# A linear-attention stage with two input buffers, extra TensorE products and new issue orders

### What is the reference?

```
xx = shift(x) - x
lora = tanh((x + xx * maa_x) @ maa_w1)          # five groups of 32
m = einsum('btfd,fdc->fbtc', lora, maa_w2)      # mw, mk, mv, mr, mg
xf = x + xx * (maa_f + m_f)                     # for f in w, k, v, r, g
r, k, v = xr @ Wr, xk @ Wk, xv @ Wv
g = tanh(xg @ gate_w1) @ gate_w2
wdec = exp(-exp(time_decay + tanh(xw @ decay_w1) @ decay_w2))
y = wkv6(r, k, v, wdec, u)                      # S = w*S + k v^T, y = r (S + u k v^T)
out = groupnorm_per_head(y) * g @ Wo
x = layernorm(x + out)                          # then router logits, softmax
```

### Which lines change?

- `xT`, the transposed input of a sequence, gets two buffers; a load waits for the last reader of the sequence two before instead of one before. `ysq`, the squares of y, is no buffer of its own any more and lies in `yn`.
- SyncE's order in a round goes from load xT, store, load xtok, stack to load xT, stack, load xtok, store.
- A new piece W of TensorE writes two 128x512 products of constants (fp32r, `w2s` by `w2s`) into the next free FB bank; nobody reads them. Six pieces W stand in a round, all before the products k0 and k1.
- The orders of TensorE, ScalarE and VectorE are new. On TensorE the two lora products (L) stand before the last third of the round instead of at its end; on VectorE `pre` (P) stands right behind the mix of v, before x is added to it.

```diff
-AHEAD = {"L": 2, "P": 2, "F": 1, "B": 0, "T": -1, "K": 2, "I": 2, "X": 0, "S": -1}
+AHEAD = {"L": 2, "P": 2, "F": 1, "B": 0, "T": -1, "K": 2, "I": 2, "X": 0, "S": -1, "W": 0}
-    "pe": "FBFBFFBFFBTFTBFTFBTFFBFFBFBBTBTBTLTLF",
-    "act": "TFFFTBTBBFFBFFBTTTTTFTFFLTLF",
-    "dve": "FBFFFBBFFBTTBTBTBFTFBBTBTBTFFBTBFPPFTLTFL",
+    "pe": "FBWFWWBWFWFBWFFBTFTFBTFBFTBFBFFBBTBLLTBTFTF",
+    "act": "FTFFTBTBBFFBBFFTTTTLTFFTLFTF",
+    "dve": "FFBFFBBFFTBTBTBTBFTFTBBTBBTBTBFPPFFLFFTLT",
     "pool": "TTTT",
-    "sp": "ISXK",
+    "sp": "IKXS",
...
-    def take(self, me, job, n):
+    def free(self, me):
         if len(self.uses) >= len(self.banks):
             old, m = self.uses[-len(self.banks)]
             me.need(*self.reader[old], m)
-        self.of[job, n] = self.banks[len(self.uses) % len(self.banks)]
+        return self.banks[len(self.uses) % len(self.banks)]
+
+    def take(self, me, job, n):
+        self.of[job, n] = self.free(me)
...
-        xT = sb("xT", [P, HP, T + 1])
+        xT = sb("xT", [P, 2, HP, T + 1])
...
-        ysq = sb("ysq", [P, 2, CH * HP, N])
+        ysq = yn[:, :, :].rearrange("p c (q g i) -> p (c q g i)", q=2, i=N).rearrange("p (q g i) -> p q g i", q=2, i=N)
...
+            def keep_clock(n):
+                for _ in range(TURNS["pe"].count("W")):
+                    bank = FB.free(me)
+                    for i in (0, 1):
+                        mm(bank[:, :], w2s[:, 2, 0:P], w2s[:, 2 * i:2 * i + 2, :].rearrange("p f n -> p (f n)"), start=True,
+                           stop=True)
+                    yield
...
-                me.need("dve", "front", "xv", n - 1)
+                me.need("dve", "front", "xv", n - 2)
```

More of the change, by code:

```diff
@@ L500, in tail @@
                 yield
-            rounds(TURNS["pe"], L=lora_of, F=front, B=back, T=tail)
+            def keep_clock(n):
[5 more added lines that the diff above has]
+                    yield
+            rounds(TURNS["pe"], L=lora_of, F=front, B=back, T=tail, W=keep_clock)
         @block.sync
@@ L509, in load_xT @@
             def load_xT(n):
-                me.need("dve", "front", "xv", n - 1)
-                sp.dma_start(xT[:, :, 1:T + 1], xT_dram[:, :, n * T:n * T + T]).then_inc(xT_in, 16)
+                me.need("dve", "front", "xv", n - 2)
+                sp.dma_start(xT[:, n % 2, :, 1:T + 1], xT_dram[:, :, n * T:n * T + T]).then_inc(xT_in, 16)
             load_xT(0)
@@ L715, in tail @@
             def tail(n):
-                me.need("dve", "tail", "ssq1", n - 1)
+                me.need("pe", "tail", "zt1", n - 1)
                 me.need("pe", "back", "y", n)
@@ L760, in _ @@
             v = nc.vector
-            v.memset(xT[:, :, 0:1], 0.0).then_inc(zeros_ready, 1)
+            v.memset(xT[:, :, :, 0:1], 0.0).then_inc(zeros_ready, 1)
             v.memset(zero[:, :], 0.0).then_inc(zeros_ready, 1)
@@ L791, in pre @@
                 me.need("dve", "front", "m_v1", n - 1)
-                me.did(v.tensor_tensor(xx[:, :, :], xT[:, :, 0:T], xT[:, :, 1:T + 1], ALU.subtract), "pre", "xx")
+                me.did(v.tensor_tensor(xx[:, :, :], xT[:, n % 2, :, 0:T], xT[:, n % 2, :, 1:T + 1], ALU.subtract), "pre", "xx")
                 yield
@@ L797, in pre @@
                     me.did(v.scalar_tensor_tensor(xxx[:, hp, :], xx[:, hp, :], col(MAA["x"], hp),
-                                                  xT[:, hp, 1:T + 1], ALU.mult, ALU.add), "pre", f"xxx{hp}")
+                                                  xT[:, n % 2, hp, 1:T + 1], ALU.mult, ALU.add), "pre", f"xxx{hp}")
                 yield
@@ L825, in front @@
                     me.need("dve", "front", f"m_{f}1", n)
-                    me.did(v.tensor_tensor(mix[f][:, :, :], mix[f][:, :, :], xT[:, :, 1:T + 1], ALU.add), "front",
+                    me.did(v.tensor_tensor(mix[f][:, :, :], mix[f][:, :, :], xT[:, n % 2, :, 1:T + 1], ALU.add), "front",
                            f"x{f}")
@@ L902, in tail @@
                     yield
-                me.need("pe", "tail", "zt1", n - 1)
+                me.need("dve", "tail", "ssq1", n)
                 for par in range(2):
```

### What did one profiled run look like?

One profiled execution on the slowest core, in us unless ns is written; L12 is line 12 of the kernel. 1 busy time (PEld: TensorE's weight loads), 2 busy tenths in 40 slices (PEclk: granted clock), 3 DMA queues, 4 the chain that ended last, 5 costly groups with the idle time before them and its releaser, 6 DMA issues. The chain is left out here.

```text
span 1548.2 us, 40257 instructions
## 1 busy us (share of the span) xinstructions
PE 1170.9 (76%) x17494; PEld 868.7 (56%) x17494; DVE 1043.4 (67%) x2274; ACT 721.2 (47%) x1218; POOL 409.6 (26%) x367
## 2 busy tenths in 40 slices
PE   4798789789789878978987863120999999999800
PEld 1355566456456556645645652120898888888800
DVE  5648767667767767876776642776676766767468
ACT  1244354345336426434543532440656657566326
POOL 4001001001001100100110111203567667677322
PEclk8989999899899989999999965555999999999955
DMA  4111221220221221122022001703356556465385
GB/s 99 43 32 36 63 58 30 58 63 25 58 72 31 47 68 50 38 58 68 20 58 72 18 15 44 290 0 108 86 136 174 150 133 179 121 167 161 40 261 187
DMA packets 96034, 132.22 MB, mean 85 GB/s; under 512 B 12913, under 2 KB 75505, under 8 KB 95345
## 3 DMA queue, kind: packets, MB, share of 16 engines
q1 hardware_dynamic: 72432, 91.09, 20.0%
q0 software_dynamic: 14912, 30.16, 8.4%
q10 hardware_dynamic: 8512, 8.39, 1.6%
HBM read 77.43 MB, written 35.39 MB: 73 GB/s over the span
## 5 line engine op out<-in xcount | busy, mean ns | idle before, releaser
L607 POOL TENSOR_TENSOR yrs<-yvar,neghalf 128x8 f32<-128x8 f32 x32 | 57.3, 1808 | 552.9 <-DVE yvar L900 552.9
L822 DVE SCALAR_TENSOR_TENSOR mix<-FB,cols,xx 128x512 f32<-128x512 f32 x160 | 112.6, 746 | 94.3 <-PE FB L352 94.3
L303 PEld LDWEIGHTS LV<-R,K 64*32 64x32 f32 x9728 | 110.3, 115 | 82.0 <-issue 49.5
L1560 PE MATMUL YB<-w2h,hh 128*128 128x256 f32 x512 | 144.1, 281 | 0.0
L1560 PE MATMUL YB<-w2l,hh 128*128 128x256 f32 x512 | 142.8, 279 | 0.0
L1560 PE MATMUL YB<-w2h,hl 128*128 128x256 f32 x512 | 142.8, 279 | 0.0
L352 PE MATMUL FB<-loras,w2s 128*128 128x512 f32 x160 | 73.5, 546 | 91.2 <-DMA loras<-lora_l 76.0
L303 PE MATMUL LV<-R,K 64*32 64x32 f32 x9728 | 124.0, 211 | 24.3 <-issue 15.5
L1341 POOL DMA_INDIRECT tmp_acc<-yg,tokadd x64 | 111.9, 1749 | 41.9 <-DVE yg L1467 23.6
L1449 DVE TENSOR_TENSOR hl<-hid,hh 128x512 fp32r<-128x512 f32 x128 | 86.2, 694 | 47.9 <-ACT hh L1397 47.8
L645 ACT ACTIVATE dg<-FB 128x512 f32<-128x512 f32 x16 | 9.6, 598 | 206.6 <-PE FB L373 206.6
(11 more groups left out here) (242 smaller groups left out, 2837.1 us busy)
## 6 DMA issues: line engine op xcount, KB each, us to landing
fw<-in_fc1T SPq DMA_DIRECT2D x16, 1024.0 KB, 8.5
fw<-in_fc2T SPq DMA_DIRECT2D x16, 1024.0 KB, 10.5
tmp_table<-table SPq DMA_DIRECT2D x16, 544.0 KB, 3.2
tmp_acc<-zeros POOLq DMA_DIRECT2D x4, 2080.0 KB, 17.5
xT<-in_xT SPq DMA_DIRECT2D x16, 512.0 KB, 3.9
loras<-lora_h SPq DMA_DIRECT2D x128, 64.0 KB, 2.4
loras<-lora_l SPq DMA_DIRECT2D x128, 64.0 KB, 2.0
xtok<-in_x SPq DMA_DIRECT2D x16, 512.0 KB, 4.7
```

The lines of the kernel that those rows point to most:

```text
L303: ins = mm(LV[s0:s0 + w, par, o:o + w], k[i, hp, t0 + s0:t0 + s0 + w], r[i, hp, t0 + tt:t0 + tt + w], start=True, stop=True, tile_position ...
L607: me.did(g.tensor_tensor(yrs[:, j, :], yvar[:, j, :], neghalf[:, :], ALU.pow), "tail", f"yr{j}")
L822: me.did(v.scalar_tensor_tensor(mix[f][:, hp, :], bank[:, :], col(MAA[f], hp), xx[:, hp, :], ALU.add, ALU.mult), "front", f"m_{f}{hp}")
L1560: ins = mm(YB[j // 2][:, half:half + C], h_[:, f, slots], w[:, f, :], start=(f == 0 and i == 0 and j % 2 == 0), stop=(f == FT - 1 and i == 2),
```

### How long did it take before?

| what | us |
|---|---|
| time, median of 3 runs (1535.76 to 1543.16) | 1538.22 |
| the profiled execution's own time | 1550.0 |
| its span | 1548.2 |
| attention stage, steady rounds (one round) | 56.70 |
| TensorE busy over the span | 1170.9 (76%) |
| VectorE busy over the span | 1043.4 (67%) |
| ScalarE busy over the span | 721.2 (47%) |

### Did it help?

Run time went down by 2.3%.

| kernel | median us | range | ratio to the kernel before | 95% interval |
|---|---|---|---|---|
| before | 1539.49 | 1535.76 to 1543.16 | 1 | |
| after | 1502.73 | 1501.13 to 1507.29 | 0.9766 | 0.9733 to 0.9800 |

A forecast was written before the change was run, and what follows sets the result against it. TensorE was taken to bound the attention stage; 56.7 - 5.1 - 2 - 1 + 4.3 gave about 53 us a round, saving 3 to 4, some 53 us over 15 to 16 rounds: 1485 us, 8 times in 10 1456 to 1518.

The forecast's parts named there:

- constant products: Six pairs W a round on TensorE, 0.71 us each: 4.3 us added, part of it filling waits for VectorE's scaling.
- lora wait: TensorE's one wait a round in the attention stage, for the stacked lora result: 5.1 us, to go wholly.
- slow clock: Granted clock of 0.73 over 13.32 us behind TensorE's lora wait: to go too, about 2 us of 11.78 busy us.
- small waits: TensorE's small waits in the slow stretch: about 1 us a round was to go too.
- main mechanism: Lora products and their copy come earlier in the attention round, so TensorE's lora wait of 5.1 us goes.
- other waits of TensorE: The small waits in the slow stretch, forecast at about 1 us less a round.
- slow stretch: The 13.32 us of a round behind TensorE's lora wait, where the granted clock reads 0.73 against 1.00 elsewhere.
- The way to a slower kernel: Lora result still late because new orders delay `pre` or ScalarE, W pairs on top: 2 us a round more, 1570 us; slower 0.05.
- The base: Attention-stage round of 56.70 us, with TensorE busy 47.47, from which the forecast sum started.

### Why was the prediction right in direction and too large?

**The main cause.** The kernel is faster because SyncE issues the copy of the lora result before the store of the probabilities, which comes later and waits for more. That line alone took the kernel from 1542.4 to 1517.8 us (ratio 0.9837) and TensorE's wait for the copy from 65.4 to 1.2 us in twelve rounds; with all else of the change in place and only that line put back the kernel took 1582.6 us (ratio 1.0257). The line also moves the load of xtok; with that load ahead of the copy, and the store behind it, the finished kernel showed no such wait. The new orders of the engines, with the two input buffers, add to it: copy order and new orders without the constant products took 1490.2 us (0.9646). The constant products take some of that away again: with them the kernel is at 0.9766, a ratio higher by 0.012, some 18 us (12.6 us by the two medians, 1502.73 and 1490.15 us).

**What was predicted.** 1485 us, in a range of 1456 to 1518; measured were 1502.73 us. The forecast was a sum for one round: minus 5.1 us of lora wait, minus 2 us of slow clock, minus 1 us of small waits, plus 4.3 us of constant products, so 3.8 us less. The steady rounds became 1.75 us shorter (55.41 to 53.66), less than half of that. The total came nearer, 36.8 us of a forecast 53, because three rounds that drain the pipeline gave 9.0 us and another 7 lie where the two traces do not show them; that the time fell well inside the range is in part luck. The main mechanism was right: three of the four terms came out close, and the fourth has the wrong sign. Term by term, over twelve rounds of the two traces:

| term | predicted, us a round | measured |
|---|---|---|
| lora wait | -5.1 | -5.45 (65.4 to 0) |
| slow clock, in the work that both kernels have | -2 | -1.8 (569.7 busy to 595.53 - 47.71 = 547.8) |
| constant products | +4.3 | +4.0 (47.71) |
| other waits of TensorE | -1 | +1.5 (idle with no releaser in the profile 11.1 to 29.5; waits for VectorE 10.9 to 11.2) |

**The step that failed** is "about 1 us of small waits in the slow stretch goes too". They grew by 1.5 us a round instead. While TensorE stood in the long wait, VectorE could catch up, SyncE's transfers could pass and TensorE's next instructions could arrive. With the wait gone, it met all three. Where only the copy order was changed, its waits for VectorE rose from 10.9 to 37.1 us in twelve rounds. With the whole change the constant products cover most of those (30.9 us without them, 11.2 with them), as the prediction had said they would in part; and holes in which the list of waits shows nothing that TensorE waits for rose from 11.1 to 29.5 us. Ten of these nineteen, 16.85 us, lie in bursts of DMA, the longest, 4.31 us, in one of three half-megabyte transfers that the new SyncE order sends back to back. With those transfers taken apart in time the holes fell to 10.0 us, none of them in a burst, and the round from 53.66 to 52.28 us; in the medians the gain is 9 us, not clear of the noise.

In these holes TensorE stands for its own next instructions, and the trace shows it by a count. An instruction queue moved 90 packets, 1.47 MB, between 164 and 808 us, and TensorE ran 22,779 matmuls and weight loads, 253 to a packet. All nineteen holes fall where TensorE's recorded instructions since the start of the trace number 256 times the packets landed by then, plus 193, and end 1.2 to 1.5 us after such a packet landed. The Trainium skill ("Runtime: NRT & Kernel Launch", section "Instruction fetch mechanics") says that an engine refills its instructions in blocks of 256 by a DMA queue of its own and that the cost of it is "mostly hidden". The trace agrees on the blocks, which come to 16 KB a packet, and on the hiding for 71 of the 90 packets here and 76 of 88 before; the others cost 29.5 and 11.1 us.

**The way to a slower kernel** was named as a lora result that still lands late while the constant products come on top, at 1570 us. With the store put back ahead of the copy that is what happened, at 1582.6 us; the order of SyncE is what kept the change from it.

**The base was one round too few.** The sum started from a single round of 56.70 us, one of the longer ones; the mean of twelve was 55.41, and they ran from 53.97 to 57.39 us. That did not enter the difference.

**The constant products** were rightly counted as a cost that is only partly hidden. They did what they are for, 17.6 us of busy time in twelve rounds returned through the clock (granted 0.97 with them, 0.95 without) and 19.7 us of waits for VectorE filled, but they took 47.7 us, and the holes with no releaser were 13.6 us longer. Left out of the finished kernel, the round fell from 53.66 to 51.73 us. Put alone into the lora wait of the kernel before, with the granted clock up from 0.93 to 0.96, they left the time as it was (0.9985, 0.9962 to 1.0008).

**What stays open.** How much of the gain beyond the copy order belongs to the TensorE order, how much to VectorE's and how much to the second input buffer was not taken apart. Nor is it shown why an instruction packet comes late: the one that ended the hole of 4.31 us took 0.96 us itself, and had started only 1.85 us after TensorE stopped. For the ten holes in bursts the transfers are shown to matter, by taking them apart; the nine others, 12.66 us, lie where the DMA engines' share is at most 0.17, and for them no cause was tested.

### What carries over to other kernels?

Put the copy that the critical engine waits for ahead of stores that nobody waits for in the round, and look in the timeline of the issuing engine at how long the ready data stood: here it was ready at 611.4 us and its copy was issued from 615.6, behind a store that came later. When a wait of 5 us goes, ask what it had been covering before you count it whole; here, with the copy order changed alone, waits for VectorE and for instructions took back 40 of 64 us. Work that only keeps a clock up must fit into waits that stay, and its worth is the difference of two timed kernels, with it and without it: a higher granted clock and a shorter visible wait came here with no gain, and then with a loss.

### What was not expected of the hardware?

TensorE stopped in the middle of a pair of products that wait for the same data, for 4.31 us, while the DMA engines' share stood at up to 1.12. This and eighteen other holes with no wait on the list took 29.5 us in twelve rounds, ten took 10.0 us once the transfers were spread, and every one of the 91 in the seven traces falls at the same place in a block of 256 instructions and ends 1.2 to 1.6 us after a packet of the instruction queue landed. The same store of the probabilities that landed in 3.2 us before (median of twelve) took 7.1 us after, in the burst. And a granted clock that rose from 0.93 to 0.96 over twelve rounds moved the time by nothing.
